# One ring of 24 places for scaled values, gelus and sums, and 12 of 32 additions by accumulating DMA

## The chip, the core and the metric

The kernel runs on one core of a Trainium2 chip. Its time is device time in microseconds; the kernel before takes 933.89 us, the median of three runs from 933.45 to 934.09. A core has TensorE (PE, matrix products and transposes into PSUM), VectorE (DVE), ScalarE (ACT), GpSimd (POOL), SyncE (SP, which here only issues DMAs) and 16 DMA engines. Each engine works through its own instructions in order; they wait for one another through semaphores.

## The reference

A small language-model layer over 32 sequences of 256 tokens, width 128, all in float32.

```python
h = pe[x]                                            # a row of a 1250-row table for each token
h = h + attn(layernorm(h), W, b)                     # a retention scan, in chunks of 2 tokens
h = h + ffn(layernorm(h), Wg, W1, b1, W2, b2)

# ffn, for the 8 experts (dff = 512) and the two largest gates, K = 2:
top_p, _ = top_k(softmax(x @ Wg), 2);  top_p = top_p / sum(top_p)
for i in range(2):
    w_in = x * top_p[..., i:i+1]
    h = gelu(einsum('btd,edf->ebtf', w_in, W1) + b1)   # every expert, every token
    out += einsum('ebtf,efd->btd', h, W2) + sum(b2)
```

Every expert is computed for every token and for both gates; a gate is a factor of a token before the gelu. Since both terms go through the same W2, the two gelus can be added before the second product.

## The kernel before

The 8192 tokens are done in 16 blocks of 512. The 8 experts' 512 hidden features make 32 chunks of 128, so that a block runs 32 times through one chain, each step on another engine:

- `hidden` (PE, line 822): W1's chunk times x, three passes (high and low halves of both operands, lines 745 to 747), into one of four PSUM banks z.
- `scale` (DVE, line 625): z times each of the two gates, one instruction of 128x1024 into zs, four buffers.
- `gelus` (ACT, line 446): gelu with the chunk's bias, zs to g, four buffers.
- `add` (POOL, line 351): the two gelus of a chunk added into s, eight places that lie where the table of the first stage was (tab_room).
- `mix` (PE, line 827): W2's chunk times s, accumulated in PSUM over the 32 chunks. It stands LAG = 8 chunks behind `hidden`: after hidden c comes mix c-8, at a block's start those of the block before. In most chunks it is one float32 product (line 840). In every fourth chunk (SPLIT_CHUNKS) s is split into s_hi (ACT, `s_high`) and s_lo (DVE, `s_low`, line 551 of the helper `low`) and multiplied in three passes.

Between these stands the preparation of the next block, each step at the chunk that the tables POOL_AT, DVE_AT, ACT_AT and PE_AT give: the gather of table rows (POOL, an indirect DMA, line 329), attention, layer norm, logits, the two largest gates. SP stores finished blocks and spreads the gates over the partitions through DRAM (lines 264 to 275). The order on each engine is the code's order: no scheduler moves anything. The waits are written out as counts: `z_ok`, `zs_ok`, `g_ok`, `s_ok` and `mixed` count chunks, and a DMA adds 16 to its semaphore when it has landed.

```python
dve.wait_ge(z_ok, b * CHUNKS + (c + 1))                    # scale: z is there,
dve.wait_ge(g_ok, b * CHUNKS + (c - ZBUFS + 1))            # and zs four chunks back was read
act.wait_ge(s_ok, b * CHUNKS + (c - ZBUFS + 1))            # gelus: g four chunks back was added
pool.wait_ge(mixed, b * CHUNKS + (c - SBUFS + 1))          # add: s eight chunks back was multiplied
```

The first block's preparation, which also computes the table of rows with q, k and v for all 1250 ids, comes ahead of the loop over blocks; the last block prepares none.

Of the kernel before, what the change touches and what calls it, by code (L numbers as in the profile page):

```python
# [37 lines left out]
ALU = mybir.AluOpType  # L38
# [10 lines left out]
CHUNKS = 32  # L49
# [1 line left out]
GAMMA = 0.984375  # L51
EPS = 1e-5

LAG = 8
ZBUFS = 4
SBUFS = 8
SPLIT_CHUNKS = range(0, CHUNKS, 4)
SPLIT_BUFS = 2
HI_LAG, LO_LAG = 2, 4
SCORE_W = 3 * P  # L60

POOL_AT = {"ids": 1, "gather": (2, 4, 6, 8), "rstd": 12, "exp": 20}
DVE_AT = {"att0": 5, "att1": 6, "att2": 7, "out": 10, "h_mid": 11, "stats": 12, "moments": 13,
          "x_lo": 19, "top": 21, "gate": 23}
ACT_AT = {"q": 0, "k": 1, "yT": 7, "norm": 14, "x_hi": 17, "gate_rows": 24}
PE_AT = {"q": 1, "k": 2, "scores0": 5, "scores1": 6, "yT": 10, "attended": 11, "xT": 19, "logits": 22,
         "gate_rows": 26}


COLS_H, COLS_Q, COLS_K, COLS_V = (slice(n * D, (n + 1) * D) for n in range(4))
# [33 lines left out]
def build(nc, tok, pe, w_qkv, b_qkv, w_gate, w1, b1, w2, b2, between_d, within_d, ident_d, out, table_d, gate_d):  # L106
# [9 lines left out]
    with ctx:  # L116
# [28 lines left out]
        euler = sb("euler", [P, TILES])  # L145


        tab_room = sb("tab_room", [P, tab_tiles * TAB_W])
# [39 lines left out]
        zs = sb("zs", [P, ZBUFS, TOPK, BLK])  # L188
        g = sb("g", [P, ZBUFS, TOPK, BLK])

        s = tab_room[:, 0:SBUFS * BLK].rearrange("p (n t) -> p n t", n=SBUFS)
        s_hi = sb("s_hi", [P, SPLIT_BUFS, BLK], F32R)
        s_lo = sb("s_lo", [P, SPLIT_BUFS, BLK], F32R)

# [122 lines left out]
        def _(pool):  # L317
# [27 lines left out]
            def exps(a):  # L345
# [2 lines left out]
                pool.wait_ge(top_rel_ok, a + 1)  # L348
                pool.tensor_tensor(top_exp[:, 1], euler[:], top_rel[:], ALU.pow).then_inc(top_exp_ok, 1)

            def add(b, c):
                pool.wait_ge(g_ok, b * CHUNKS + (c + 1))
                if not (first(b) and c < SBUFS):
                    pool.wait_ge(mixed, b * CHUNKS + (c - SBUFS + 1))
                pool.tensor_tensor(s[:, c % SBUFS, :], g[:, c % ZBUFS, 0, :], g[:, c % ZBUFS, 1, :],  # L355
                                   ALU.add).then_inc(s_ok, 1)

            def add_bias(j):
                pair = tab[:, j:j + TAB_STORE, D:]
# [52 lines left out]
        def _(act):  # L412
# [32 lines left out]

            def gelus(b, c):
                act.wait_ge(zs_ok, b * CHUNKS + (c + 1))
                if not (first(b) and c < ZBUFS):
                    act.wait_ge(s_ok, b * CHUNKS + (c - ZBUFS + 1))
                act.activation(g[:, c % ZBUFS], zs[:, c % ZBUFS], ACT.Gelu,  # L450
                               bias=b1_col[:, c:c + 1]).then_inc(g_ok, 1)

            def s_high(b, c):
                n = SPLIT_CHUNKS.index(c)
                if n >= SPLIT_BUFS:
                    act.wait_ge(mixed, b * CHUNKS + (SPLIT_CHUNKS[n - SPLIT_BUFS] + 1))
# [76 lines left out]
        def _(dve):  # L533
# [208 lines left out]
        def _(te):  # L742
# [219 lines left out]
```

## Time and profile before

| what | us |
|---|---|
| median of three runs | 933.89 |
| the profiled execution | 934.59 |
| its span, first to last instruction | 932.8 |
| PE busy, DVE busy | 896.6, 889.1 |
| POOL busy, ACT busy | 795.4, 710.0 |
| first scale of block 0, end of the last scale of block 15 | 45.96, 921.66 |

The mean granted TensorE clock is 0.99 of full speed, and the DMA engines move 39 GB/s on average. Busy shares are averages over the whole span. An engine's idle time is put down to what released it. A PE that is shown busy can be a PE that overlaps two matmuls, so its pace is read from the starts of its instructions and from the chain of waits. The kernel has one core, so there is one span.

### The profile page before, as it was taken

The numbers are of one execution on the slowest core, as the hardware profiler recorded it, in microseconds if no ns is written. First come the engines' busy times: TensorE is split into PE (matmuls) and PEld (weight loads), VectorE is DVE, ScalarE is ACT, GpSimd is POOL, SyncE is SP. The second block draws the span as 40 slices with busy tenths as digits, with TensorE's granted clock in tenths as the row PEclk, the third lists the DMA queues.
The fourth block names the chain that finished last, engine by engine and source line by source line (L and its number), as shares of the span: only waits on it lengthen the run. The fifth ranks groups of instructions, "written<-read, shape, count | busy, mean of one in ns | idle before, by whom it ended". The sixth has DMA issues, their size and how long they took to land.

```text
span 932.8 us, 13847 instructions
## 1 busy us (share of the span) xinstructions
PE 896.6 (96%) x3502; PEld 603.7 (65%) x3502; DVE 889.1 (95%) x1261; ACT 710.0 (76%) x820; POOL 795.4 (85%) x703
## 2 busy tenths in 40 slices
PE   6678999999999999999999999999999999999998
PEld 5455666666666676666667666666766666666664
DVE  5789999999999999999999999999999999999995
ACT  2457878778786877878687887869788786888885
POOL 3467989989898998989899898989989899888985
PEclk9898999999999999999999999999999999999999
DMA  7720010201101010110101011010101102000000
GB/s 230 149 63 12 25 54 24 58 1 46 34 25 56 23 55 2 46 34 23 56 23 38 20 34 45 24 56 23 34 23 35 45 23 56 22 2 12 24 12 11
DMA packets 29141, 36.80 MB, mean 39 GB/s; under 512 B 10349, under 2 KB 20593, under 8 KB 29090
## 3 DMA queue, kind: packets, MB, share of 16 engines
q1 hardware_dynamic: 24162, 20.30, 7.6%
q0 software_dynamic: 4928, 15.99, 6.1%
q14 instruction: 40, 0.33, 0.1%
q8 instruction: 11, 0.18, 0.1%
HBM read 29.47 MB, written 6.82 MB: 39 GB/s over the span
## 4 chain that ended last, share of the span: by engine, by line
PE 59%; DVE 26%; issue 11%; POOL 1%; DMA 1%; DVEq 1%; ACT 0%; POOLq 0%; ACTq 0%
PE acc L840 23%; DVE zs L635 15%; PE z L745 9%; PE z L747 8%; PE z L746 8%; DVE s_lo L551 3%; PE acc L747 2%; PE acc L746 2%; PE acc L745 2%; PE even L752 1%; PE odd L803 1%; DVE att L562 1%; DVE stats L536 1%; DVE w_lo L551 1%; DVE att L579 1%
## 5 line engine op out<-in xcount | busy, mean ns | idle before, releaser
L355 POOL TENSOR_TENSOR tab_room<-g 128x512 f32<-128x512 f32 x512 | 673.8, 1336 | 66.7 <-ACT g L450 59.5
L450 ACT ACTIVATE g<-zs,cols 128x1024 f32<-128x1024 f32 x512 | 576.8, 1146 | 178.3 <-DVE zs L635 168.4
L635 DVE TENSOR_TENSOR zs<-z,w_raw 128x1024 f32<-128x1024 f32 x512 | 602.1, 1212 | 13.4 <-PE z L747 8.5
L840 PE MATMUL acc<-tab_room,w_sb 128*128 128x512 f32 x768 | 392.8, 594 | 0.0
L745 PE MATMUL z<-x_hi,w_hi 128*128 128x512 f32 x512 | 313.5, 612 | 10.3 <-DVE zs L635 9.3
L747 PE MATMUL z<-x_hi,w_lo 128*128 128x512 f32 x512 | 203.4, 397 | 0.0
L746 PE MATMUL z<-x_lo,w_hi 128*128 128x512 f32 x512 | 203.1, 397 | 0.0
L551 DVE TENSOR_TENSOR s_lo<-tab_room,s_hi 128x512 fp32r<-128x512 f32 x128 | 175.3, 1369 | 0.7 <-ACT s_hi L416 0.4
L840 PEld LDWEIGHTS acc<-tab_room,w_sb 128*128 128x128 f32 x768 | 145.3, 189 | 35.8 <-issue 1.7
L745 PEld LDWEIGHTS z<-x_hi,w_hi 128*128 128x128 f32 x512 | 97.7, 191 | 90.2 <-issue 55.2
L746 PEld LDWEIGHTS z<-x_lo,w_hi 128*128 128x128 f32 x512 | 98.0, 191 | 62.2 <-issue 55.8
L747 PEld LDWEIGHTS z<-x_hi,w_lo 128*128 128x128 f32 x512 | 96.9, 189 | 23.0
L416 ACT ACTIVATE s_hi<-tab_room 128x512 fp32r<-128x512 f32 x128 | 78.8, 616 | 2.0 <-PE acc L747 1.9
L329 POOL DMA_INDIRECT rows<-row_q_k_v_by_id,ids_now x60 | 62.7, 1044 | 10.0 <-issue 6.5
L745 PE MATMUL acc<-s_hi,w_hi 128*128 128x512 f32 x128 | 51.2, 400 | 2.5 <-DVE s_lo L551 2.5
L747 PE MATMUL acc<-s_hi,w_lo 128*128 128x512 f32 x128 | 51.2, 400 | 0.0
L746 PE MATMUL acc<-s_lo,w_hi 128*128 128x512 f32 x128 | 50.9, 398 | 0.0
L425 ACT ACTIVATE xn<-h_mid,minus_shift,rstd 128x128 f32<-128x128 f32 x64 | 26.2, 479 | 5.5 <-POOL minus_shift L343 5.5
L745 PEld LDWEIGHTS acc<-s_hi,w_hi 128*128 128x128 f32 x128 | 24.0, 188 | 9.5 <-DVE s_lo L551 2.3
L746 PEld LDWEIGHTS acc<-s_lo,w_hi 128*128 128x128 f32 x128 | 24.1, 188 | 6.1 <-issue 0.5
L747 PEld LDWEIGHTS acc<-s_hi,w_lo 128*128 128x128 f32 x128 | 24.0, 188 | 5.4
L335 POOL TENSOR_TENSOR var_eps<-mean_var,eps 128x4 f32<-128x4 f32 x17 | 3.4, 202 | 25.3 <-DVE mean_var L547 25.3
(112 smaller groups left out, 553.8 us busy)
## 6 DMA issues: line engine op xcount, KB each, us to landing
w_raw<-gate_by_token SPq DMA_DIRECT2D x15, 512.0 KB, 3.7
out_h<-w_raw SPq DMA_DIRECT2D x16, 256.0 KB, 2.6
row_q_k_v_by_id<-tab_room SPq DMA_DIRECT2D x5, 448.0 KB
w_raw<-in_L_ffn_W SPq DMA_DIRECT2D x1, 2048.0 KB, 8.4
rows<-row_q_k_v_by_id,ids_now POOLq DMA_INDIRECT x60, 3.4
tab_room<-in_L_tok_pe SPq DMA_DIRECT2D x2, 280.0 KB
row_q_k_v_by_id<-tab_room SPq DMA_DIRECT2D x5, 52.0 KB
gate_by_token<-gate_rows SPq DMA_DIRECT2D x15, 4.0 KB
```

Of the source, the lines that this page charges most:

```text
L329: pool.indirect_dma_start(out=dst, out_offset=None, in_=table, in_offset=bass.IndirectOffsetOnAxis(ap=ids_now[:, t:t + 1], axis=0)).then_i ...
L355: pool.tensor_tensor(s[:, c % SBUFS, :], g[:, c % ZBUFS, 0, :], g[:, c % ZBUFS, 1, :], ALU.add).then_inc(s_ok, 1)
L416: act.activation(dst, src, ACT.Copy).then_inc(done, 1)
L425: act.activation(xn[:, t, :], h_mid[:, par, t, :], ACT.Identity, bias=minus_shift[:, t:t + 1], scale=rstd[:, t:t + 1]).then_inc(normed, 1)
L450: act.activation(g[:, c % ZBUFS], zs[:, c % ZBUFS], ACT.Gelu, bias=b1_col[:, c:c + 1]).then_inc(g_ok, 1)
L536: dve.bn_stats(stats[:, t, :], src[:, t, :]).then_inc(done, 1)
L551: dve.tensor_tensor(dst, full, hi.bitcast(F32), ALU.subtract).then_inc(done, 1)
L635: dve.tensor_tensor(zs[:, c % ZBUFS], both, gate_all[:, par], ALU.mult).then_inc(zs_ok, 1)
L745: te.matmul(psum, w_hi, m_hi, start=start, stop=False)
L746: te.matmul(psum, w_hi, m_lo, start=False, stop=False)
L747: return te.matmul(psum, w_lo, m_hi, start=False, stop=stop)
L840: mm = te.matmul(acc[par][:], w2_sb[:, c, :], s[:, c % SBUFS, :], **ends)
```

## The change

The buffers zs, g and s become one ring of 24 places of 128x512: 8 for the first gate's part (PART_SLOTS), 16 for the second gate's part, which later holds the sum (SUM_SLOTS). The scale of chunk c writes place c % 8 and place 8 + c % 16; the gelu works on the two in place; the addition adds the part into the sum place, in place. Places 14 to 23 are the table's room of the first stage.

Of a block's 32 additions, those of chunks 0 to 3, 8 to 11 and 16 to 19 are made by three DMAs (DMA_SUMS, DMA_RUN = 4), each with an accumulating add over four neighbouring places: 128 partitions of 2048 numbers, 1 MB of parts added into 1 MB of sums. POOL issues one after the addition of the chunk that follows the four, having waited for the DMA before it. POOL makes the other 20 additions.

A scale no longer waits for `g_ok` four chunks back. It waits for the sum of chunk c-8, from POOL (`s_ok`) or from the DMA (`dma_sum_ok`), since it overwrites that chunk's part, and for mix c-16, since it overwrites that chunk's sum. The gelus wait only for their scale, POOL's additions only for their gelus. LAG is 12 instead of 8. The split chunks, still eight a block, are 5 and 7 of every eight. The tables place the next block's preparation about two chunks later; the gathers follow chunks 4, 5, 6 and 7.

```diff
-LAG = 8
+LAG = 12
 ZBUFS = 4
-SBUFS = 8
-SPLIT_CHUNKS = range(0, CHUNKS, 4)
+SUM_SLOTS = 16
+PART_SLOTS = 8
+SLOTS = SUM_SLOTS + PART_SLOTS
+TAB_SLOTS = 10
+DMA_SUMS = (0, 8, 16)
+DMA_RUN = 4
+IN_DMA_SUM = [any(n <= c < n + DMA_RUN for n in DMA_SUMS) for c in range(CHUNKS)]
+POOL_SUMS = IN_DMA_SUM.count(False)
+SPLIT_CHUNKS = [c for c in range(CHUNKS) if c % 8 in (5, 7)]
...
-POOL_AT = {"ids": 1, "gather": (2, 4, 6, 8), "rstd": 12, "exp": 20}
+POOL_AT = {"ids": 1, "gather": (4, 5, 6, 7), "rstd": 14, "exp": 22}
...
+        def both_slots(c):
+
+            at, step = c % PART_SLOTS, PART_SLOTS + c % SUM_SLOTS - c % PART_SLOTS
+            return ring[:, at:at + step + 1:step, :]
...
+        def await_sum(eng, b, c):
+
+            if c < 0:
+                b, c = b - 1, c + CHUNKS
+            if IN_DMA_SUM[c]:
+                eng.wait_ge(dma_sum_ok, (b * len(DMA_SUMS) + (1 + DMA_SUMS.index(c - c % DMA_RUN))) * 16)
+            else:
+                eng.wait_ge(s_ok, b * POOL_SUMS + (1 + IN_DMA_SUM[:c].count(False)))
...
+            def dma_add(b, c):
+                sums = ring[:, PART_SLOTS + c % SUM_SLOTS:PART_SLOTS + c % SUM_SLOTS + DMA_RUN, :]
+                parts = ring[:, c % PART_SLOTS:c % PART_SLOTS + DMA_RUN, :]
+                pool.dma_start(sums.rearrange("p n t -> p (n t)"), parts.rearrange("p n t -> p (n t)"),
+                               accum_op=ALU.add).then_inc(dma_sum_ok, 16)
+
             def add(b, c):
                 pool.wait_ge(g_ok, b * CHUNKS + (c + 1))
-                if not (first(b) and c < SBUFS):
-                    pool.wait_ge(mixed, b * CHUNKS + (c - SBUFS + 1))
-                pool.tensor_tensor(s[:, c % SBUFS, :], g[:, c % ZBUFS, 0, :], g[:, c % ZBUFS, 1, :],
-                                   ALU.add).then_inc(s_ok, 1)
+                pool.tensor_tensor(sum_slot(c), sum_slot(c), part_slot(c), ALU.add).then_inc(s_ok, 1)
...
-                    add(b, c)
+                    if c - DMA_RUN in DMA_SUMS and not (first(b) and c == DMA_SUMS[0] + DMA_RUN):
+                        pool.wait_ge(dma_sum_ok, (b * len(DMA_SUMS) + DMA_SUMS.index(c - DMA_RUN)) * 16)
+                    if not IN_DMA_SUM[c]:
+                        add(b, c)
+                    if c - DMA_RUN in DMA_SUMS:
+                        dma_add(b, c - DMA_RUN)
...
             def gelus(b, c):
                 act.wait_ge(zs_ok, b * CHUNKS + (c + 1))
-                if not (first(b) and c < ZBUFS):
-                    act.wait_ge(s_ok, b * CHUNKS + (c - ZBUFS + 1))
-                act.activation(g[:, c % ZBUFS], zs[:, c % ZBUFS], ACT.Gelu,
+                act.activation(both_slots(c), both_slots(c), ACT.Gelu,
                                bias=b1_col[:, c:c + 1]).then_inc(g_ok, 1)
...
                 dve.wait_ge(z_ok, b * CHUNKS + (c + 1))
-                if not (first(b) and c < ZBUFS):
-                    dve.wait_ge(g_ok, b * CHUNKS + (c - ZBUFS + 1))
+                if not (first(b) and c < PART_SLOTS):
+                    await_sum(dve, b, c - PART_SLOTS)
+                if first(b) and c == SUM_SLOTS - TAB_SLOTS:
+                    dve.wait_ge(tab_stored, 16 * len(TAB_PARTS) * (tab_tiles // TAB_STORE))
+                if not (first(b) and c < SUM_SLOTS):
+                    dve.wait_ge(mixed, b * CHUNKS + (c - SUM_SLOTS + 1))
                 both = z[c % ZBUFS][:].rearrange("p (o n) -> p o n", o=1).broadcast_to([P, TOPK, BLK])
-                dve.tensor_tensor(zs[:, c % ZBUFS], both, gate_all[:, par], ALU.mult).then_inc(zs_ok, 1)
+                dve.tensor_tensor(both_slots(c), both, gate_all[:, par], ALU.mult).then_inc(zs_ok, 1)
```

On POOL, at the start of the second block, the kernel before has these rows; line 355 is `add`, the DMA of line 329 a gather of 128 table rows, and "waits" names the semaphores:

```order
L321 COPY ids_now<-ids 128x4 [waits rows_gathered]
L355 TENSOR_TENSOR tab_room<-g 128x512 [waits g_ok,mixed,h_mid_ok,ids_now_ok]
L329 DMA rows<-row_q_k_v_by_id,ids_now 128x512
L355 TENSOR_TENSOR tab_room<-g 128x512 [waits mixed,g_ok] x2
L329 DMA rows<-row_q_k_v_by_id,ids_now 128x512
```

The copy of the ids stands behind addition 1 and the first gather behind addition 2. In the changed kernel the same place on POOL reads so; line 397 is `add`, and line 392 the accumulating DMA:

```order
L359 COPY ids_now<-ids 128x4 [waits rows_gathered]
L397 TENSOR_TENSOR ring<-ring 128x512 [waits dma_sum_ok,g_ok,h_mid_ok,ids_now_ok]
L392 DMA ring<-ring 128x2048
L367 DMA rows<-row_q_k_v_by_id,ids_now 128x512
L397 TENSOR_TENSOR ring<-ring 128x512 [waits g_ok]
L367 DMA rows<-row_q_k_v_by_id,ids_now 128x512
```

The first addition of the block is now that of chunk 4; the DMA that adds chunks 0 to 3 stands behind it, and the gathers follow one to a chunk.

On DVE, in the second block around chunks 7 to 12, the kernel before has these rows; line 635 is `scale`, line 551 `s_low`, line 617 the sum that ends the block before:

```order
L635 TENSOR_TENSOR zs<-z,w_raw 128x1024 [waits g_ok,z_ok]
L551 TENSOR_TENSOR s_lo<-tab_room,s_hi 128x512 [waits s_hi_ok]
L635 TENSOR_TENSOR zs<-z,w_raw 128x1024 [waits g_ok,z_ok] x2
L617 TENSOR_TENSOR w_raw<-even,h_mid 128x512 [waits y_psum]
L635 TENSOR_TENSOR zs<-z,w_raw 128x1024 [waits g_ok,z_ok]
L586 TENSOR_TENSOR h_mid<-odd,rows 128x512 [waits o_ok,attended]
```

These are scale 8, s_lo of chunk 4, scales 9 and 10, the end of the block before, scale 11 and a step of the next block's preparation. In the changed kernel, on DVE, from scale 8 to scale 12 (line 683 is `scale`, 595 `s_low`, 661 the sum that ends the block before):

```order
L683 TENSOR_TENSOR ring<-z,w_raw 128x2x512 [waits mixed,dma_sum_ok,z_ok] x2
L595 TENSOR_TENSOR s_lo<-ring,s_hi 128x512 [waits s_hi_ok]
L683 TENSOR_TENSOR ring<-z,w_raw 128x2x512 [waits mixed,dma_sum_ok,z_ok] x2
L595 TENSOR_TENSOR s_lo<-ring,s_hi 128x512 [waits s_hi_ok]
L683 TENSOR_TENSOR ring<-z,w_raw 128x2x512 [waits mixed,s_ok,z_ok]
L661 TENSOR_TENSOR w_raw<-even,h_mid 128x512 [waits y_psum]
```

Scales 8 to 11 wait for the DMA's semaphore, scale 12 for POOL's; two s_lo, of chunks 5 and 7, stand behind scales 9 and 11, and the end of the block before moves behind scale 12.

## Rows read from the trace of the kernel before

**Rows 1.** The page's busy time, share of the span, instructions.

```profile
PE 896.6 (96%) x3502; PEld 603.7 (65%) x3502; DVE 889.1 (95%) x1261; ACT 710.0 (76%) x820; POOL 795.4 (85%) x703
```

**Rows 2.** The page's chain that ended last, shares of the span by engine.

```profile
PE 59%; DVE 26%; issue 11%; POOL 1%; DMA 1%; DVEq 1%; ACT 0%; POOLq 0%; ACTq 0%
```

**Rows 3.** Busy us in a stretch: PE, PEld, DVE, ACT, POOL; clock, DMA share, GB/s.

```profile
335.00:390.00 55.00, 54.36 (x215) 36.66 (x214) 54.36 (x76) 43.69 (x51) 49.26 (x44) 1.00 0.11 34
```

**Rows 4.** Waits from 280 to 445: us in total, times, longest.

```profile
PEld z L745 <- DVE zs L635: 5.4, 9, 1.2
...
PE z L745 <- DVE zs L635: 2.1, 3, 0.8
```

**Rows 5.** Line 275 on SP's queue: ns min/median/max, first and last start.

```profile
L275 SPq FUSED_REGOPS  x12: 52/55/67, 183.0 to 787.2; - x12
```

**Rows 6.** Lines by form: xcount | busy us, mean ns | idle us before.

```profile
L551 DVE TENSOR_TENSOR s_lo<-tab_room,s_hi 128x512 fp32r<-128x512 f32 x128 | 175.3, 1369 | 0.7 <-ACT s_hi L416 0.4
L416 ACT ACTIVATE s_hi<-tab_room 128x512 fp32r<-128x512 f32 x128 | 78.8, 616 | 2.0 <-PE acc L747 1.9
...
L551 DVE TENSOR_TENSOR x_lo<-even,x_hi 128x512 fp32r<-128x512 f32 x16 | 11.1, 692 | 3.2 <-ACT xT L431 3.2
```

**Rows 7.** DVE's timeline: start us, us, what (merged where equal ones follow).

```profile
67.43 0.68 DVE L551 TENSOR_TENSOR s_lo<-tab_room,s_hi 128x512 fp32r<-128x512 f32 x1
...
444.44 1.21 DVE L635 TENSOR_TENSOR zs<-z,w_raw 128x1024 f32<-128x1024 f32 x1
...
451.62 1.21 DVE L635 TENSOR_TENSOR zs<-z,w_raw 128x1024 f32<-128x1024 f32 x1
...
479.34 0.17 DVE L600 TENSOR_SCALAR odd<-top_exp 128x4 f32<-128x4 f32 x1
...
479.93 1.22 DVE L635 TENSOR_TENSOR zs<-z,w_raw 128x1024 f32<-128x1024 f32 x1
...
487.77 4.60 DVE L635 TENSOR_TENSOR zs<-z,w_raw 128x1024 f32<-128x1024 f32 x4
```

**Rows 8.** Timelines of DVE, ACT and POOL: one chunk's scale, gelu, addition, a gather.

```profile
459.19 1.21 DVE L635 TENSOR_TENSOR zs<-z,w_raw 128x1024 f32<-128x1024 f32 x1
...
460.43 1.15 ACT L450 ACTIVATE g<-zs,cols 128x1024 f32<-128x1024 f32 x1 [0.57 <-DVE zs L635]
...
461.66 1.28 POOL L355 TENSOR_TENSOR tab_room<-g 128x512 f32<-128x512 f32 x1 [0.43 <-ACT g L450]
...
448.16 0.96 POOL L329 DMA_INDIRECT rows<-row_q_k_v_by_id,ids_now  x1 [0.16 <-issue]
```

**Rows 9.** The page's DMA issues: xcount, KB each, median us to landing.

```profile
out_h<-w_raw SPq DMA_DIRECT2D x16, 256.0 KB, 2.6
...
w_raw<-in_L_ffn_W SPq DMA_DIRECT2D x1, 2048.0 KB, 8.4
rows<-row_q_k_v_by_id,ids_now POOLq DMA_INDIRECT x60, 3.4
```

**Rows 10.** Busy us in the stretch in which the weights load.

```profile
15.00:18.00 3.00, 3.00 (x21) 2.28 (x20) 0.81 (x5) 0.90 (x2) 0.00 (x0) 1.00 1.04 394
```

**Rows 11.** DVE's timeline: first scales of blocks 0, 1, 15, last scales.

```profile
45.96 3.49 DVE L635 TENSOR_TENSOR zs<-z,w_raw 128x1024 f32<-128x1024 f32 x3 [2.83 <-ACT w_raw L420]
...
54.57 1.22 DVE L635 TENSOR_TENSOR zs<-z,w_raw 128x1024 f32<-128x1024 f32 x1 [0.22 <-PE z L747]
...
103.57 4.61 DVE L635 TENSOR_TENSOR zs<-z,w_raw 128x1024 f32<-128x1024 f32 x4
...
872.86 2.34 DVE L635 TENSOR_TENSOR zs<-z,w_raw 128x1024 f32<-128x1024 f32 x2
...
918.01 3.65 DVE L635 TENSOR_TENSOR zs<-z,w_raw 128x1024 f32<-128x1024 f32 x3
```

**Rows 12.** Busy us in a stretch of block 0 in which PE idles.

```profile
74.00:82.00 8.00, 5.21 (x13) 2.70 (x12) 7.97 (x13) 3.35 (x5) 4.88 (x7) 0.72 0.00 2
```

More of the change, by code:

```diff
@@ L60 @@
 SCORE_W = 3 * P
-POOL_AT = {"ids": 1, "gather": (2, 4, 6, 8), "rstd": 12, "exp": 20}
[L65 to L69, printed above, removed]
+POOL_AT = {"ids": 1, "gather": (4, 5, 6, 7), "rstd": 14, "exp": 22}
+DVE_AT = {"att0": 5, "att1": 6, "att2": 7, "out": 12, "h_mid": 13, "stats": 14, "moments": 15,
+          "x_lo": 21, "top": 23, "gate": 25}
+ACT_AT = {"q": 0, "k": 1, "yT": 10, "norm": 16, "x_hi": 19, "gate_rows": 26}
+PE_AT = {"q": 1, "k": 2, "scores0": 5, "scores1": 6, "yT": 14, "attended": 12, "xT": 21, "logits": 24,
+         "gate_rows": 28}
 COLS_H, COLS_Q, COLS_K, COLS_V = (slice(n * D, (n + 1) * D) for n in range(4))
@@ L145, in build @@
         euler = sb("euler", [P, TILES])
-        tab_room = sb("tab_room", [P, tab_tiles * TAB_W])
+        ring = sb("ring", [P, SLOTS, BLK])
+        ring_flat = ring[:].rearrange("p n t -> p (n t)")
+        tab_room = ring_flat[:, (SLOTS - TAB_SLOTS) * BLK:]
+        assert tab_tiles * TAB_W == TAB_SLOTS * BLK
         tab = tab_room[0:tab_p].rearrange("p (j n) -> p j n", j=tab_tiles)
@@ L187, in build, with sum_slot, part_slot @@
         o = spare[:, 2 * TOPK + 1].rearrange("p (t d) -> p t d", d=D)
-        zs = sb("zs", [P, ZBUFS, TOPK, BLK])
-        g = sb("g", [P, ZBUFS, TOPK, BLK])
-        s = tab_room[:, 0:SBUFS * BLK].rearrange("p (n t) -> p n t", n=SBUFS)
+        def sum_slot(c):
+            return ring[:, PART_SLOTS + c % SUM_SLOTS, :]
+        def part_slot(c):
+            return ring[:, c % PART_SLOTS, :]
+        def both_slots(c):
+            at, step = c % PART_SLOTS, PART_SLOTS + c % SUM_SLOTS - c % PART_SLOTS
+            return ring[:, at:at + step + 1:step, :]
         s_hi = sb("s_hi", [P, SPLIT_BUFS, BLK], F32R)
@@ L235, in build @@
         z_ok, zs_ok, g_ok, s_ok = sem("z_ok"), sem("zs_ok"), sem("g_ok"), sem("s_ok")
+        dma_sum_ok = sem("dma_sum_ok")
         w2_hi_ok, w2_lo_ok, s_hi_ok, s_lo_ok = sem("w2_hi_ok"), sem("w2_lo_ok"), sem("s_hi_ok"), sem("s_lo_ok")
         mixed, yT_ok, y_psum, o_ok, stored = (sem(n) for n in ("mixed", "yT_ok", "y_psum", "o_ok", "stored"))
+        def await_sum(eng, b, c):
[5 more added lines that the diff above has]
+                eng.wait_ge(s_ok, b * POOL_SUMS + (1 + IN_DMA_SUM[:c].count(False)))
         def run_blocks(body_of):
@@ L258, in tab_bank, with split_chunks_of, split_part @@
             return (z[3], acc[0], acc[1])[j % TAB_BANKS]
+        def split_chunks_of(w):
+            return w[:].rearrange("p (g e) d -> p g e d", e=8)[:, :, 5:8:2, :]
+        def split_part(w):
+            return w[:].rearrange("p (g e) d -> p g e d", e=2)
         block = ctx.enter_context(nc.Block())
@@ L458, in s_high @@
                     act.wait_ge(mixed, (b - 1) * CHUNKS + (SPLIT_CHUNKS[-1] + 1))
-                act.wait_ge(s_ok, b * CHUNKS + (c + 1))
-                round_off(s_hi[:, n % SPLIT_BUFS, :], s[:, c % SBUFS, :], s_hi_ok)
+                await_sum(act, b, c)
+                round_off(s_hi[:, n % SPLIT_BUFS, :], sum_slot(c), s_hi_ok)
             act.wait_ge(pool_consts, 5)
@@ L501, in _ @@
             act.wait_ge(w2_in, 16)
-            round_off(w2_hi[:], w2_sb[:, SPLIT_CHUNKS.start:SPLIT_CHUNKS.stop:SPLIT_CHUNKS.step, :], w2_hi_ok)
+            round_off(split_part(w2_hi), split_chunks_of(w2_sb), w2_hi_ok)
             for k in range(TOPK):
@@ L621, in s_low @@
                 n = SPLIT_CHUNKS.index(c)
-                low(s_lo[:, n % SPLIT_BUFS, :], s[:, c % SBUFS, :], s_hi[:, n % SPLIT_BUFS, :], s_hi_ok,
+                low(s_lo[:, n % SPLIT_BUFS, :], sum_slot(c), s_hi[:, n % SPLIT_BUFS, :], s_hi_ok,
                     b * len(SPLIT_CHUNKS) + (n + 1), s_lo_ok)
@@ L698, in _ @@
             top_two(0)
-            low(w2_lo[:], w2_sb[:, SPLIT_CHUNKS.start:SPLIT_CHUNKS.stop:SPLIT_CHUNKS.step, :], w2_hi[:], w2_hi_ok, 1, w2_lo_ok)
+            low(split_part(w2_lo), split_chunks_of(w2_sb), split_part(w2_hi), w2_hi_ok, 1, w2_lo_ok)
             gates(0)
@@ L831, in mix @@
                 else:
-                    te.wait_ge(s_ok, b * CHUNKS + (c + 1))
+                    await_sum(te, b, c)
                 if c == 0 and not first(b, 2):
@@ L839, in mix @@
                 else:
-                    mm = te.matmul(acc[par][:], w2_sb[:, c, :], s[:, c % SBUFS, :], **ends)
+                    mm = te.matmul(acc[par][:], w2_sb[:, c, :], sum_slot(c), **ends)
                 mm.then_inc(mixed, 1)
```

## The prediction

> **What bounds the kernel now.** I read the page's busy times first. PE and DVE are both busy nearly all the time, 896.6 and 889.1 us of a span of 932.8 [rows 1], and the reader is to see that two engines share the limit. The chain that ended last decides who leads: PE holds 59% of it, DVE 26%, "issue" 11%, and POOL, whose work the change takes away, 1% [rows 2]. A stretch of the steady state says the same: of 55 us PE is busy 54.36, DVE 54.36, POOL 49.26, at a granted clock of 1.00 [rows 3]. So the waits have to say how much PE would gain if DVE were free at once. In the 165 us from 280 to 445, three blocks, PE waited for a scale (the operation that writes zs) 2.1 us by its own row and 5.4 us by the row of its weight loads [rows 4]: 0.7 to 1.8 us a block. The block itself lasts 54.93 us: a register operation that SP makes once in each looped block stands 12 times between 183.0 and 787.2 us, and 604.2 / 11 = 54.93 [rows 5]. PE's own pace is thus 53.1 to 54.2 us a block, and no relief of DVE or POOL can go below it.
>
> **What the change removes.** POOL makes 20 additions a block instead of 32. That alone is off the path. It matters through DVE: s_lo is 128x512 on DVE with both inputs in SBUF and takes 1369 ns on average, x_lo of the same size, with one input in PSUM, 692 [rows 6]; an s_lo that met no addition took 0.68 us [rows 7]. The new split chunks are 5 and 7 of every eight, so that six of the eight s_lo stand at chunks 1, 3, 9, 11, 17 and 19, while POOL has chunks to skip. I count those six at 0.68 and the last two, at 25 and 27, at 1.37: 6 x 0.68 + 2 x 1.37 = 6.8 against 8 x 1.369 = 10.95, so DVE has 4.1 us a block less to do, about 50.2 instead of 54.3 (54.36 of 55 busy, taken to 54.93).
>
> **What the change adds.** Three times a block a closed loop. Scale n+8 (n = 0, 8, 16) overwrites a part that the DMA of chunks n to n+3 still reads; it waits for that DMA's semaphore. The DMA stands on POOL behind addition n+4, which waits for gelu n+4, which waits for scale n+4. DVE takes its work in order, so everything behind scale n+8 waits too, and then ACT, POOL and, once its four z banks are full, PE. The length P of the loop outside DVE, from the end of scale n+4 to scale n+8: 0.03 us to the gelu, 1.15 gelu, 0.08 to the addition, 1.28 addition, 0.16 to the next DMA issue [rows 8], together 2.70; then X, from issue to landing of the accumulating DMA.
>
> X has no row. The nearest are the gathers on the same queue: each brings 128 rows of 2 KB, 256 KB, and lands 3.4 us after its issue [rows 9]. X can't well be below 3.4, with four times the bytes. An accumulate must read 1 MB of parts and 1 MB of sums before it writes 1 MB. At the best rate that three microseconds of the trace show, 394 GB/s [rows 10], the bytes over a gather's own cost:
> - one pass of 1 MB: 3.4 + (1.05 - 0.26) MB / 394 GB/s = 5.4 us
> - both reads, 2.1 MB, the write beside them: 3.4 + 1.84 / 0.394 = 8.06 us
> - by SP's two rows of loads and stores, 256 KB in 2.6 and 2048 KB in 8.4 us [rows 9], 1.79 MB more cost 5.8 us: 3.4 + 5.8 = 9.2 us
> - all three passes one after another, 3.1 MB: 3.4 + 2.88 / 0.394 = 10.7 us
>
> I take the second, since the operands are two and the rate is one that the trace has; P = 2.70 + 8.06 = 10.76 us.
>
> The gather row lands later than the Trainium skill would have it: DMA: Bandwidth & Descriptors, section "Anatomy of one DMA", fits a constant of about 2.0 us plus the bytes over 436 GB/s, which for 256 KB is 2.6 against 3.4 measured [rows 9]. By that rule X for 2.1 MB would be 6.8 us and the time about 1044 us, an estimate. The same skill's Collectives: The Full Stack, "The bandwidth ceiling", says that an adding transfer runs at half the rate of a copy, since it reads two sources through one queue, and that the add itself is free; no run so far shows it, and it would mean the second of the four values rather than the first.
>
> **The sum for a block.** DVE's own work, not in the gaps: scales follow each other at 1.13 us (four in 4.60 = 3 x 1.13 + 1.21 [rows 7]). From scale n to the end of scale n+4 there are five scales and two s_lo: 5 x 1.13 + 0.08 + 2 x 0.60 (0.68 less the overlap of 0.08) = 6.93, three times 20.8. Chunks 24 to 31: 8 x 1.13 = 9.04, the gates 0.59 (479.34 to 479.93 [rows 7]), two s_lo of 1.37 less the overlap: 12.2. That is 33.0. The three gaps held 17.2 of DVE's work (50.2 - 33.0), the longest, scale 5 to scale 8 with the attention between them, 451.62 - 444.44 = 7.18 us [rows 7]: each is shorter than 10.76, so the loop sets it. Block: 33.0 + 3 x 10.76 = 65.3 us, 10.4 more than 54.93, with DVE idle 3 x 10.76 - 17.2 = 15 us of it. PE needs 53.1 to 54.2 in that time and waits for the rest.
>
> Whole kernel, against the profiled execution, 934.59 us (span 932.8): blocks 1 to 14, 14 x 10.4 = 145.6. Block 0 ran 61.0 us, from 45.96 to the last of the four scales that start at 103.57, at 106.97 [rows 11]; its first five scales end 9.8 us after the start, held by other things, so 9.8 + 2 x 6.93 + 12.2 + 32.3 = 68.2, 7.2 more. Block 15 has no next block to prepare and ran 47.7 us, 873.99 to 921.66 [rows 11]; now 20.8 + 11.2 (no gates, two s_lo of about 1.2) + 32.3 = 64.3, 16.6 more. The tail: chunk 31 is now a split chunk, so s_hi (0.62 us [rows 6]) and s_lo stand behind the last addition, +1.1. Sum: 934.6 + 145.6 + 7.2 + 16.6 + 1.1 = 1105.1; the median of the runs lies 0.7 below the profiled execution, so 1104 us. Each microsecond of X is worth 3 x 16 = 48 us.
>
> **Edits at nothing.** LAG 12 for 8 moves mixes on PE past four more hidden chunks: the count is the same, the first block has four fewer, the end four more, hidden behind the last scale, gelu and addition. The next block's preparation moves by about two chunks; SP's gate load follows it, and a block that waits 15 us hides that. Each scale has one wait more; a register operation took 55 ns on SP [rows 5], so 0 to 1.8 us a block, and I take 0, since DVE waits anyway. The gathers now queue behind an accumulate, a block ahead of their use.
>
> **Rivals.**
> - The accumulate is nearly free to DVE, X about 3.4: P = 6.1, DVE needs 33.0 + 7.2 + 6.1 + 6.1 = 52.4 us, PE paces the block at 53.1 to 54.2, and the shorter s_lo pays: 14 x 1.2 = 17 us less, block 15 +2.6 and the tail +1.1: 921 us, faster. For it: DMA engines are idle most of the time, 34 GB/s in rows 3. Against it: four times a gather's bytes in a gather's time. Chance 0.11. It ends where X passes 4.3; about there lies no change, 0.03.
> - One pass, X = 5.4, P = 8.1: block 57.3, 14 x 2.4 = 33.2, block 15 +8.6, tail +1.1: 977 us. For it: reads and writes may overlap. Against it: two operands are read. Chance 0.22.
> - Three passes in turn or an add slower than the reads, X = 10.7, P = 13.4: block 73.2, 14 x 18.3 = 256, blocks 0 and 15 +15.1 and +24.5: 1231 us. Chance 0.15.
> - PE's idling lowers its clock: where PE was busy 5.21 of 8 us, the granted clock was 0.72 [rows 12], some 4.5 us at half speed, so 2.2 us of work lost. Three such a block make 6.7, and PE at 60.7 us is still under 65.3. It decides only beyond 11 us lost a block; I give it no chance of its own.
>
> **How the numbers follow.** The forecast, X from 7 to 9.2, has 0.49, and its own range is 1054 to 1159. Slower by over 0.2% (what this kernel's runs can tell from no change, some 2 us): 0.49 + 0.22 + 0.15 = 0.86; within: 0.03; faster: 0.11. The range of 8 in 10 goes from the one-pass case, with some room, 960, to 1200, and leaves out the faster end and most of the last case.
>
> **What would show it.** Before scale 8, 16 and 24 of each block (line 683) DVE idles 3.6, 5 and 6.5 us, ended by the DMA of line 392, which lands 8 us after its issue; a block lasts 65 us; s_lo's mean falls to about 0.9 us; POOL's additions sum to some 420 us; PE's waits for the scales grow to some 11 us a block. Wrong would be: DMA landings near 4 us or below, no idle time at those three scales, or a block at 54 us with PE never waiting.

## The result and the profile after

The changed kernel takes 1095.99 us, the median of four runs from 1093.15 to 1097.38, against 933.94 for the kernel before on the same chip: a ratio of 1.1731, 95% interval 1.1708 to 1.1754. The forecast was 1104. The profiled execution has a span of 1093.1 us.

The page's busy times and the chain that ended last, of the kernel after, answer [rows 1] and [rows 2]:

```profile
PE 946.1 (87%) x3502; PEld 623.9 (57%) x3502; DVE 813.7 (74%) x1261; ACT 716.9 (66%) x820; POOL 581.3 (53%) x559
...
issue 30%; PE 30%; POOL 21%; DMA 10%; DVE 6%; ACT 1%; POOLq 0%; DVEq 0%; ACTq 0%
```

No engine is busy nearly all the time any more. PE's share of the chain fell from 59% to 30%, and POOL, which has a quarter less to do, holds 21% of it: its additions stand in the loop now. PE's busy time rose by 50 us for the same 3502 instructions; the mean granted clock of the span fell from 0.990 to 0.946.

Next a steady stretch of the kernel after, the same 55 us as [rows 3] and then 65 us that are about one block (the start of each row is its bounds and its length; then busy us of PE, PEld, DVE, ACT and POOL, the granted clock, DMA share, GB/s), and the register operation on SP's queue that comes once a looped block, as in [rows 5]:

```profile
568.00:633.00 65.00, 57.02 (x215) 37.52 (x214) 50.16 (x76) 44.23 (x50) 35.19 (x34) 0.95 0.34 77
335.00:390.00 55.00, 50.21 (x187) 32.78 (x185) 42.62 (x68) 37.07 (x43) 32.80 (x31) 0.97 0.32 69
```

```profile
L313 SPq FUSED_REGOPS  x12: 52/55/67, 205.5 to 918.7; - x12
```

A block lasts (918.7 - 205.5) / 11 = 64.84 us in place of 54.93, and DVE works 50.16 us of it and idles the rest. Where it idles, the waits say (us in total, times, longest):

```profile
PEld z L793 <- DVE ring L683: 176.5, 150, 6.2
DVE ring L683 <- DMA ring<-ring: 132.4, 37, 7.1
PE z L793 <- DVE ring L683: 123.5, 49, 5.8
ACT s_hi L462 <- PE acc L795: 74.8, 41, 4.4
...
DVE ring L683 <- issue: 38.7, 8, 6.2
DVE w_raw L661 <- PE even L800: 24.6, 15, 3.9
```

The scale (line 683) waits for the accumulating DMA. The eight waits put down to "issue" are the same wait: they stand before scales 16 and 24 of blocks 0, 1, 14 and 15, and each ends 0.08 us after a DMA's landing. PE waits for the scales, 7.7 to 11.0 us a block (123.5 and 176.5 over 16) where it was 0.7 to 1.8. One turn of the loop, in block 8, from the timelines of DVE, POOL and DVE again (start us, us, instruction, in brackets the idle time before it and what ended it):

```profile
574.72 2.35 DVE L683 TENSOR_TENSOR ring<-z,w_raw 128x1024 f32<-128x1024 f32 x2
...
577.20 1.28 POOL L397 TENSOR_TENSOR ring<-ring 128x512 f32<-128x512 f32 x1 [7.96 <-ACT ring L494]
578.42 0.90 POOL L392 DMA_DIRECT2D ring<-ring  x1
...
586.15 2.36 DVE L683 TENSOR_TENSOR ring<-z,w_raw 128x1024 f32<-128x1024 f32 x2 [3.04 <-DMA ring<-ring]
602.66 2.36 DVE L683 TENSOR_TENSOR ring<-z,w_raw 128x1024 f32<-128x1024 f32 x2 [2.27 <-DMA ring<-ring]
620.60 2.36 DVE L683 TENSOR_TENSOR ring<-z,w_raw 128x1024 f32<-128x1024 f32 x2 [5.57 <-DMA ring<-ring]
```

The first row holds scales 4 and 5; scale 4 ends 1.21 us into it, at 575.93. Its gelu ends and addition 4 starts at 577.20, the DMA is issued at 578.42, scale 8 starts at 586.15: 10.2 us after the end of scale 4, with 3.04 us of idle DVE at its end. Scales 16 and 24 show the same. How long the DMA takes, and the groups that answer [rows 6] and the landings that answer [rows 9]:

```profile
DMA to landing us min/median/max: 6.9/7.1/8.6
```

```profile
L397 POOL TENSOR_TENSOR ring<-ring 128x512 f32<-128x512 f32 x320 | 422.2, 1352 | 454.9 <-ACT ring L494 454.1
...
L595 DVE TENSOR_TENSOR s_lo<-ring,s_hi 128x512 fp32r<-128x512 f32 x128 | 89.3, 698 | 7.9 <-ACT s_hi L462 7.4
...
ring<-ring POOLq DMA_DIRECT2D x48, 1024.0 KB, 7.1
w_raw<-gate_by_token SPq DMA_DIRECT2D x15, 512.0 KB, 3.7
out_h<-w_raw SPq DMA_DIRECT2D x16, 256.0 KB, 2.3
...
rows<-row_q_k_v_by_id,ids_now POOLq DMA_INDIRECT x60, 4.1
```

### The profile page after: what moved, and what is told of

The parts are those of the page before. It is cut to its first block, busy times and chain, and to the rows that moved or that the text cites. A ratio compares the mean times of both kernels' runs of the same rounds, so it can differ in the third digit from the quotient of the medians.

```text
span 1093.1 us, 13037 instructions
## 1 busy us (share of the span) xinstructions
PE 946.1 (87%) x3502; PEld 623.9 (57%) x3502; DVE 813.7 (74%) x1261; ACT 716.9 (66%) x820; POOL 581.3 (53%) x559
## 4 chain that ended last, share of the span: by engine, by line
issue 30%; PE 30%; POOL 21%; DMA 10%; DVE 6%; ACT 1%; POOLq 0%; DVEq 0%; ACTq 0%
POOL ring L397 17%; PE acc L888 12%; DMA ring<-ring 10%; PE z L793 4%; PE z L795 4%; PE z L794 4%; DVE ring L683 4%; POOL rstd L375 1%; POOL ring L392 1%; PE even L800 1%; POOL rows L367 1%; PE odd L835 1%; PE odd L836 1%; PE odd L837 1%; PE acc L795 1%
## 5 line engine op out<-in xcount | busy, mean ns | idle before, releaser
L683 DVE TENSOR_TENSOR ring<-z,w_raw 128x1024 f32<-128x1024 f32 x512 | 606.8, 1217 | 223.0 <-DMA ring<-ring 132.4
L494 ACT ACTIVATE ring<-ring,cols 128x1024 f32<-128x1024 f32 x512 | 576.9, 1146 | 257.1 <-DVE ring L683 254.5
L397 POOL TENSOR_TENSOR ring<-ring 128x512 f32<-128x512 f32 x320 | 422.2, 1352 | 454.9 <-ACT ring L494 454.1
L793 PE MATMUL z<-x_hi,w_hi 128*128 128x512 f32 x512 | 327.6, 640 | 123.5 <-DVE ring L683 123.5
L888 PE MATMUL acc<-ring,w_sb 128*128 128x512 f32 x768 | 410.7, 619 | 0.0
L793 PEld LDWEIGHTS z<-x_hi,w_hi 128*128 128x128 f32 x512 | 100.8, 197 | 225.1 <-DVE ring L683 176.5
L888 PEld LDWEIGHTS acc<-ring,w_sb 128*128 128x128 f32 x768 | 152.0, 198 | 38.7 <-issue 2.2
L462 ACT ACTIVATE s_hi<-ring 128x512 fp32r<-128x512 f32 x128 | 79.6, 622 | 77.6 <-PE acc L795 74.8
L595 DVE TENSOR_TENSOR s_lo<-ring,s_hi 128x512 fp32r<-128x512 f32 x128 | 89.3, 698 | 7.9 <-ACT s_hi L462 7.4
L392 POOL DMA_DIRECT2D ring<-ring x48 | 44.4, 925 | 0.0
L661 DVE TENSOR_TENSOR w_raw<-even,h_mid 128x512 f32<-128x512 f32 x16 | 11.0, 690 | 24.6 <-PE even L800 24.6
```

The costliest lines, as they stand in the source:

```text
L392: pool.dma_start(sums.rearrange("p n t -> p (n t)"), parts.rearrange("p n t -> p (n t)"), accum_op=ALU.add).then_inc(dma_sum_ok, 16)
L397: pool.tensor_tensor(sum_slot(c), sum_slot(c), part_slot(c), ALU.add).then_inc(s_ok, 1)
L462: act.activation(dst, src, ACT.Copy).then_inc(done, 1)
L494: act.activation(both_slots(c), both_slots(c), ACT.Gelu, bias=b1_col[:, c:c + 1]).then_inc(g_ok, 1)
L595: dve.tensor_tensor(dst, full, hi.bitcast(F32), ALU.subtract).then_inc(done, 1)
L683: dve.tensor_tensor(both_slots(c), both, gate_all[:, par], ALU.mult).then_inc(zs_ok, 1)
```

## The experiments

The theory to test: the time is set by the closed loop, scale n+4, gelu, addition n+4, DMA, scale n+8, three times a block. Its rivals: the other edits (the ring, LAG 12, two buffers of s_hi with split chunks 5 and 7, the tables) cost the time, or the transfers slow the engines by their traffic in SBUF.

**Without the DMAs, all else kept.** POOL makes all 32 additions.

```diff
-DMA_SUMS = (0, 8, 16)
+DMA_SUMS = ()
```

> The ring, LAG 12, the new split chunks, the tables and the three waits of each scale stay; the three DMAs go, and POOL makes all 32 additions. Theory 1 (the closed loop scale n+4, gelu, addition, DMA, scale n+8 costs the time): the loop through POOL alone is eight chunks long and never late, so a block is back near 55 us and the kernel at 925 to 945 us; s_lo meets additions again, 1.2 to 1.4 us on average. Theory 2 (the ring, the extra wait or the moved steps cost it): still 1000 us or more. Theory 3 (the DMAs' traffic slows engines or other transfers): also back near 934, so this run alone doesn't tell 1 from 3.

Measured: 941.41 us, ratio 1.0092 (1.0066 to 1.0118). Of the 162 us, 154.6 go with the DMAs; the other edits together, with all additions on POOL, cost 0.9%, about 9 us. They are not nothing, and POOL's share of the chain is 36%. The waits name POOL ahead of s_hi (33.8 us, 22 times), ahead of the scales only for 2.8 us; which of the edits costs the 0.9% is not shown.

```profile
PE 39%; POOL 36%; issue 16%; DVE 7%; ACT 1%; DMA 1%; POOLq 0%; DVEq 0%; ACTq 0%
```

**Half the run.** Two chunks in each DMA: six sums a block by DMA instead of twelve, 512 KB of parts, issued behind addition n+2, two chunks earlier.

```diff
-DMA_RUN = 4
+DMA_RUN = 2
```

> Three DMAs of two chunks each (0 and 1, 8 and 9, 16 and 17) instead of four: 6 of 32 additions and half the bytes; POOL makes 26. The DMA stands behind addition n+2, so six chunks lie between the scale that it follows and scale n+8. Theory 1: it lands about 4.9 us after its issue, P = 2.7 + 4.9 = 7.6 us, and the five scales with their s_lo and small steps that lie between fill 6.5 to 9 us, so almost nothing is waited for: 54 to 56 us a block, 920 to 955 us. Theory 3 (traffic): half of the loss stays, about 1015 us. Theory 2: near 1096 us.

Measured: 933.26 us, ratio 1.0008 (0.9995 to 1.0022), PE with 77% of the chain. Three DMAs a block are still there; only their size and their distance from scale n+8 changed, and all of the loss is gone. That speaks against a cost that a DMA has by merely being there.

**A plain copy in place of the add.** The DMA loses its accumulate, so that the twelve sums of a block hold one gate's gelu instead of two; issued at the same place, the same bytes written, half the bytes read.

```diff
-                               accum_op=ALU.add).then_inc(dma_sum_ok, 16)
+                               ).then_inc(dma_sum_ok, 16)
```

> The three DMAs copy the parts over the sums instead of adding them (the sums of these 12 chunks hold one gate's gelu alone): 1 MB is read instead of 2 MB, by the same queue, issues and waits. If the accumulate's 7.1 us go by the bytes read: it lands near 4.6 us, P falls to 7.3, the stalls nearly go, some 960 to 985 us. If they go by the bytes written or by a count of descriptors: still 7 us and 1096 us.

Measured in one run: 981.92 us. The landings of the last two kernels, first the two-chunk accumulate, then the four-chunk copy:

```profile
ring<-ring POOLq DMA_DIRECT2D x48, 512.0 KB, 4.6
```

```profile
ring<-ring POOLq DMA_DIRECT2D x48, 1024.0 KB, 4.6
```

An accumulate of 512 KB and a copy of 1 MB both land in 4.6 us; the accumulate of 1 MB lands in 7.1. That is as if the landing went by the bytes read, 1 MB, 1 MB and 2 MB: 2.5 us per MB above some 2.1 us, an estimate from the two accumulates. The trace does not list the second read: copy and accumulate have the same packets and bytes, but a packet of 8 KB takes 331 ns in the copy and 644 ns in the accumulate (medians). And the time goes by the landing: 2.5 us less of X gave 114.1 us, 45.6 us for each microsecond, where the prediction's rule of three loops in 16 blocks says 48.

**Sixteen part places.** Scale n+8 then overwrites another place, and the same place is written only at scale n+16.

```diff
-PART_SLOTS = 8
+PART_SLOTS = 16
```

> 16 places for parts instead of 8, a ring of 32: a scale waits for the sum 16 chunks back, not 8. DMAs, bytes, issues and all else stay. Theory 1: between scale n+4 and scale n+16 lie twelve chunks, some 18 us against 10.3, so DVE never waits for a DMA; mix n, twelve chunks behind hidden n, still has about 13 us against some 11: PE sets the pace, 53 to 54.5 us a block, 912 to 930 us, s_lo near 0.7. Theory 3 (traffic): still 1050 us or more, since the traffic is the same in less time. Theory 2 (extra waits, LAG, moved steps): near 1096 us.

Measured: 976.28 us, ratio 1.0468 (1.0436 to 1.0499). The gain is 120 us, but the time lies 46 us above the range expected. DVE no longer waits for the DMA. In the waits of this kernel PE does, and s_hi waits for a mix:

```profile
ACT s_hi L462 <- PE acc L795: 88.2, 49, 4.4
...
PEld acc L888 <- DMA ring<-ring: 47.7, 30, 2.6
PE acc L888 <- DMA ring<-ring: 35.0, 31, 2.1
DVE s_lo L595 <- ACT s_hi L462: 34.2, 19, 3.1
```

Mix n needs the DMA too, twelve chunks behind hidden n, and the DMA is issued only five chunks after scale n: the sum comes 1 to 2 us late (35.0 us in 31 waits, the longest 2.1). And s_hi, with two buffers, waits for the mix of a split chunk, which LAG 12 has put four chunks later. Neither had cost much while the loop was there: in the changed kernel PE did not wait for the DMA ahead of a mix, and the wait of s_hi was covered, as a run below shows. No run takes only one of the two away.

**The DMA issued earlier.** It goes out once gelu n+3 is done, behind a small addition of 4 numbers a partition, instead of behind addition n+4; eight part places as in the changed kernel.

```diff
-                    if c - DMA_RUN in DMA_SUMS:
-                        dma_add(b, c - DMA_RUN)
+                    if c - DMA_RUN + 1 in DMA_SUMS:
+                        ...
+                        pool.wait_ge(g_ok, b * CHUNKS + (c + 1))
+                        pool.tensor_tensor(warm[:], minus_one[:], minus_one[:], ALU.add)
+                        dma_add(b, n)
```

> The changed kernel with each accumulating DMA issued straight after gelu n+3 (POOL waits for it, makes a 4-number addition, and issues) instead of behind addition n+4. Landing, bytes, ring and waits stay. Theory 1: the loop loses the addition (1.28 us) and one scale with the s_lo before it (1.13 + 0.60), about 2.8 us three times a block; 48 x 2.8 = 134 us less, so 955 to 985 us. Theory 2b (the stall is ACT's: s_hi of a split chunk now waits for a mix that stands behind a later hidden chunk, and holds the gelus behind it): little changes, above 1060 us.

Measured: 980.77 us, ratio 1.049 (1.0458 to 1.0521), as expected. The DMA is as long as before (7.3 us), the scales and additions are the same, and s_lo takes 741 ns for 698: the loop is shorter, by the addition and a chunk's distance. The wait of the scales for the DMA falls from 132.4 to 53.2 us.

**Four buffers for the split halves**, in the changed kernel, with the wait counted to match.

```diff
-SPLIT_BUFS = 2
+SPLIT_BUFS = 4
```

> The changed kernel with four buffers for s_hi and s_lo instead of two, each waiting for the mix four split chunks back. Theory 1: ACT's 75 us of waiting for PE ahead of s_hi go, but the loops through the DMA stay: 1080 to 1100 us. Theory 2b: the time falls by 40 us or more, below 1055 us.

Measured: 1093.25 us, ratio 1.1698 (1.1669 to 1.1726). The 74.8 us for which ACT waits for a mix cost some 3 us at most, within the spread of the runs, as long as the loop is there: with two buffers that wait is covered.

**All three waits taken away.** Sixteen part places, the early issue and four split buffers together (two buffers of the first stage were laid into the ring to make room).

```diff
-PART_SLOTS = 8
+PART_SLOTS = 16
-SPLIT_BUFS = 2
+SPLIT_BUFS = 4
```

> 16 places for parts, DMAs issued after gelu n+3, four buffers for the split sums (two tiles of the first stage lie in the ring to make room). The run with 16 places alone took 976 us, and its waits name PE, which waits 35 to 48 us for the DMA at mix n, and ACT, which waits 88 us for PE ahead of s_hi. If these two are what was left: the DMA lands 2.8 us earlier, in time for mix n, ACT waits for nothing, and PE sets the pace: 53 to 54.5 us a block, 905 to 925 us. Theory 3 (the same 48 MB of DMA traffic, now hidden by no wait, slows the engines): above 950 us.

Measured: 924.55 us, ratio 0.9902 (0.9882 to 0.9922), faster than both kernels. The chain, and s_lo:

```profile
PE 92%; DVE 3%; DMA 2%; issue 1%; POOL 1%; ACT 0%; DVEq 0%; POOLq 0%
...
L598 DVE TENSOR_TENSOR s_lo<-ring,s_hi 128x512 fp32r<-128x512 f32 x128 | 125.8, 983 | 1.9 <-ACT s_hi L465 1.9
```

The same three 1 MB DMAs a block, and 171 us less than in the changed kernel. So their traffic was not the cost; the wait for them was.

**The same with two chunks in a DMA** and the issue where the change put it.

```diff
-DMA_RUN = 4
+DMA_RUN = 2
```

> 16 places for parts, DMAs of two chunks (6 of 32 additions), issued behind addition n+2, four buffers for the split sums. With nothing left to wait for: PE's pace, 905 to 925 us; POOL makes 26 additions, s_lo meets some, near 0.95 us. If it stands at 930 or more although no engine waits for a DMA, then the moved preparation steps, not the DMAs, hold PE.

Measured: 922.59 us, ratio 0.9881 (0.9858 to 0.9904), PE again 92% of the chain: the best of all kernels, though its interval overlaps the last one's.

**The same without DMAs**, to price what the DMAs bring once nothing waits for them.

```diff
-DMA_SUMS = (0, 8, 16)
+DMA_SUMS = ()
```

> 16 places for parts, four buffers for the split sums, no DMA: POOL makes all 32 additions. It tells what the DMAs are worth once nothing waits for them. If they are worth what they take from POOL and from s_lo's wait: DVE has its 54 us a block again and shares the limit with PE, 928 to 945 us, s_lo 1.2 us or more. If the gain of the last two runs came from the places and buffers alone: 918 to 926 us.

Measured: 948.8 us, ratio 1.0165 (1.0139 to 1.0192), a little above the range. Here 127 of the 128 s_lo overlap an addition on POOL:

```profile
PE 63%; DVE 19%; issue 8%; POOL 8%; DMA 1%; DVEq 0%; ACT 0%; POOLq 0%
...
L595 DVE TENSOR_TENSOR s_lo<-ring,s_hi 128x512 fp32r<-128x512 f32 x128 | 185.7, 1451 | 2.2 <-ACT s_hi L462 2.2
```

So with the room that the ring then has, the DMAs are worth 24 to 26 us. This kernel is 7 us slower than the one without DMAs and with eight part places (941.41), and no run shows why; against that one the DMAs are worth 17 to 19 us. Shorter s_lo (1451 to 983 ns over 128 is 60 us of DVE's time) is the part of it that the rows show.

**A fourth DMA**, chunks 24 to 27, in the 924.55 kernel.

```diff
-DMA_SUMS = (0, 8, 16)
+DMA_SUMS = (0, 8, 16, 24)
```

> As the run with 16 places, early issue and four buffers (924.6 us), with a fourth DMA for chunks 24 to 27: 16 additions by DMA, 16 by POOL, a third more traffic. Theory 1 (only a wait that is late costs): PE's pace, 918 to 930 us. Theory 3 (traffic): the loss grows with it, 930 us or more, and e10 with half the traffic of e9 would then have been its first sign (2 us).

Measured: 938.42 us, ratio 1.0058 (1.0032 to 1.0084): theory 1's gain did not come, and the time lies in theory 3's range. From block 3 to block 12 the blocks last some 57.8 and 52.6 us in turn (53.5 and 54.8 in the kernel with three). At the end of a long one the next scale 0 stands 7.8 to 8.1 us behind SP's load of the next gates (3.6 to 5.0 in the kernel with three), otherwise 4.3 to 4.9; that load goes out within 0.4 us of the fourth accumulate. Two more runs ask whether it is this meeting or the number four.

**The fourth DMA two chunks later**, when the gate load's packets are over.

```diff
-                    if c - DMA_RUN + 1 in DMA_SUMS:
-                        n = c - DMA_RUN + 1
+                    n = 24 if c == 29 else c - DMA_RUN + 1
+                    if n in DMA_SUMS and c != 27:
```

> The kernel with the four DMAs, but the fourth (chunks 24 to 27) is issued two chunks later, behind addition 29, when the packets of SP's gate load should be over. Theory 1, the fourth accumulate and the gate load for the next block lie on the DMA engines at the same time and the gates come late: now scale 0 stands 4 to 5 us after the gate load's issue in every block, no block of 57.8 us is left, 918 to 932 us. Theory 2, four accumulating DMAs a block are one too many wherever they lie (their packets slow DVE, ACT or PE, or the fourth comes late for its mix): 935 us or more.

**Three DMAs, of chunks 8, 16 and 24.**

```diff
-DMA_SUMS = (0, 8, 16, 24)
+DMA_SUMS = (8, 16, 24)
```

> Three DMAs a block again, but for chunks 8, 16 and 24 in place of 0, 8 and 16; everything else as in the kernel with the four. Theory 1 (accumulate 24 collides with the gate load): scale 0 is late as with four, blocks of some 57 us stand in the trace, 932 to 945 us. Theory 2 (four are one too many): as with the three at 0, 8 and 16, 920 to 930 us.

Measured: 986.12 us (ratio 1.0549, 1.0509 to 1.0589) with the later fourth, 940.26 us (1.0068, 1.0044 to 1.0092) with the three shifted. The gate load's landing on the two pages, and the timelines of POOL, SP and DVE at a block's start, the three shifted first, then the later fourth:

```profile
484.61 0.90 POOL L392 DMA_DIRECT2D ring<-ring  x1
484.69 0.33 SPq L309 DMA_DIRECT2D w_raw<-gate_by_token  x1
492.62 2.36 DVE L686 TENSOR_TENSOR ring<-z,w_raw 128x1024 f32<-128x1024 f32 x2 [4.35 <-PE z L798]
...
w_raw<-gate_by_token SPq DMA_DIRECT2D x15, 512.0 KB, 4.4
```

```profile
501.11 0.33 SPq L309 DMA_DIRECT2D w_raw<-gate_by_token  x1
505.20 0.88 POOL L392 DMA_DIRECT2D ring<-ring  x1
506.10 2.36 DVE L686 TENSOR_TENSOR ring<-z,w_raw 128x1024 f32<-128x1024 f32 x2 [1.41 <-PE acc L798]
...
w_raw<-gate_by_token SPq DMA_DIRECT2D x15, 512.0 KB, 3.7
```

With three DMAs the late scale 0 is there again, as long as one of them is issued beside the gate load; with four it is gone (3.7 to 5.1 us in every block) when the fourth keeps 4 us away. So it is the place of the DMA, not the number. The time of the later fourth was still a miss, and in the range of theory 2, because the moved DMA is now late for its own mix, in the waits of that kernel:

```profile
PEld acc L891 <- DMA ring<-ring: 45.6, 18, 4.8
PE acc L891 <- DMA ring<-ring: 38.0, 16, 4.3
```

The row of the first timeline puts the late scale 0 down to z, but its own z was done at 487.0, 5.6 us before it, and the gate load lands at 489.0, 3.6 us before it. So it waits for neither. The loop over blocks (line 275) has two blocks in its body, and the late ones are blocks 4, 6, 8, 10 and 12, which start behind its branch back. That branch on DVE's queue, and the register operation that is the next instruction behind it, with the three shifted, with the later fourth, and with the three at 0, 8 and 16:

```profile
L275 DVEq COMPARE_BRANCH  x1: 68/68/68, 485.8 to 485.8; - x1
L275 DVEq FUSED_REGOPS  x1: 63/63/63, 492.2 to 492.2; - x1
```

```profile
L275 DVEq COMPARE_BRANCH  x1: 68/68/68, 502.2 to 502.2; - x1
L275 DVEq FUSED_REGOPS  x1: 63/63/63, 505.7 to 505.7; - x1
```

```profile
L275 DVEq COMPARE_BRANCH  x1: 68/68/68, 478.3 to 478.3; - x1
L275 DVEq FUSED_REGOPS  x1: 62/62/62, 481.8 to 481.8; - x1
```

DVE goes on 6.3 to 6.7 us after its branch where an accumulate was issued 1.2 us ahead of the branch, and 3.3 to 3.6 us after it in the other two kernels. Each time a packet of 8 KB on the page's "instruction" queue (q14) ends 1.5 us before DVE goes on; it starts 4.5 to 4.9 us after the branch beside the accumulate, 1.5 to 1.8 without it. So DVE waits, as far as these times tell, for its own next instructions, whose load stands behind the accumulate's packets; the trace does not say whose instructions a packet brings. Whether the accumulate does it alone is open, since the gate load is issued 1.1 us ahead of the branch in all these kernels. Two blocks together last 110.4 and 110.7 us with the accumulate there and 108.2 with the three at 0, 8 and 16; five branches make 11 to 12 us, most of the 14 and 16 that the two kernels lose.

## Why the prediction came out

**The mechanism** was right. The scales that wait are 8, 16 and 24, for the DMA of line 392, and taking the loop apart at any place (a shorter transfer, an earlier issue, more places) gives 114 to 120 us back each time.

**X, the landing, was sized too long**: 8.06 us against 7.1 measured. The failing step is chiefly the constant: it took the gather's 3.4 us less its bytes, some 2.7 us, as the fixed cost, and 2.7 us for each 1024 KB read; the runs show some 2.1 and 2.5. That two sources are read, which was the choice among the four values, fits the landings, and the packets that take twice as long. The Trainium skill's DMA: Bandwidth & Descriptors, "Anatomy of one DMA", applied to both reads, came to 6.8, nearer than my term, and for 1 MB read it gives 4.4 (an estimate) beside 4.6 measured. Its rule missed the gather [rows 9] by 0.8 us and comes within 0.3 us of these. The rule in the Trainium skill's Collectives: The Full Stack, "The bandwidth ceiling", agrees as well: 644 ns for a packet of the accumulate and 331 for one of the copy are close to half the rate, with nothing visible for the add itself.

**The way to the DMA and the block outside the gaps were sized too short**, and the errors nearly cancel. These are means over blocks 1 to 14, from the starts of the scales and the issues. From the end of scale n+4 to the issue of the DMA it took 2.9, 2.5 and 3.5 us for n = 0, 8 and 16, where 2.70 was forecast, and the landing 7.6, 7.1 and 7.1. The three gaps come to 30.9 us, not 32.3; the rest of the block is 34.0, not 33.0. In that rest DVE works 1.0 us less than forecast, the last two s_lo being short, and idles 1.9 us that the sum had at none, chiefly ahead of scales that wait for z or for an addition on POOL. So 65.3 stood against 64.84 a block, and 15 us of DVE's idle time against 15.4. But only 10.9 us of it stand before the three scales, in block 8 for instance 3.04, 2.27 and 5.57 where 3.6, 5 and 6.5 were forecast. With X = 7.1 put into the prediction's own sum, it gives 33.0 + 3 x 9.8 = 62.4 us a block and some 1058 us: the forecast is as near as it is by luck, because its terms missed in opposite directions.

**The ends of the sum**, read from the starts of the blocks' first scales. Blocks 1 to 14 gave 140.7 us where 145.6 were forecast, block 0 4.2 for 7.2, block 15 (60.1 us) 12.4 for 16.6, the tail 0.8 for 1.1; the stage before the first scale took 2.1 us more, forecast at nothing. These sum to 160.2, the difference of the spans (1093.1 - 932.8) being 160.3.

**s_lo** fell further than forecast, to a mean of 698 ns over all eight and not for six. POOL's additions sum to 422.2 us for 420.

**Edits at nothing** missed: the kernel without DMAs was 0.9% slower than before, and there is the wait of s_hi for a mix (74.8 us) that LAG 12 makes with two buffers. It costs some 3 us at most in the changed kernel and shows only once the loop is gone (88.2 us with sixteen part places, and s_lo behind it 34.2).

**The rivals.** The nearly free accumulate would have needed a still shorter X than said. At X = 4.6 the prediction's sum has a block of about the old length (33.0 + 3 x 7.3 = 54.9); the copy ran 57.9. By the measured 45.6 us per us, drawn on in a straight line, the kernel would be even at about 3.5 us, not 4.3. The clock: its mean granted value fell to 0.946, so the lower level, 1.2 GHz, held for about 118 us of the span (0.054 x 1093 / 0.5), against 19 us before (0.010 x 933 / 0.5). With all three waits taken away it is 0.991 again. PE still waits 7.7 to 11.0 us a block for the scales, so its slower stretches lie beside that wait; no run took the clock alone away.

## What to carry to other kernels

Moving work to an accumulating DMA takes engine time away and adds a latency; count, for each buffer that the DMA reads or writes, how many steps lie between its issue and the next use, and give it that many places. Here the same DMAs are a loss of 17% with eight part places and a gain of 1% with sixteen, an early issue and enough buffers behind. When such a wait is removed, look for those it covered: here a mix that needed the sum, and s_hi's two buffers, came up at once. And a large DMA issued just ahead of the branch that closes a loop can hold up the engine behind that branch: here DVE, by some 3 us each time.

## What the runs showed of the hardware

- An accumulate between places of SBUF landed as late as a copy of twice its size: 4.6 us for 512 KB, 7.1 us for 1 MB, and 4.6 us for a plain copy of 1 MB. Its issue held POOL for 0.9 us, that of the copy for 0.6.
- DVE's first instruction behind the branch of its loop came 3.3 to 3.6 us after the branch with a load of 512 KB issued 1.1 us ahead of it, and 6.3 to 6.7 us with an accumulate of 1 MB issued at 1.2 us beside that load. On POOL, ACT and SP the same step took 0.2 to 0.3 us.
- s_lo, with both inputs in SBUF, took 684 ns on average where no addition on POOL overlapped it (85 of the changed kernel's 128) and 1457 where one did, in the kernel with 16 places and no DMA (127 of 128).
